# Loading the experts' weights from the next stage's sync program, and another order of TensorE's work in the second sweep

**Profile.** One profiled execution on the slowest core, in us unless ns is written; L12 is line 12 of the kernel. 1 busy time (PEld: TensorE's weight loads), 2 busy tenths in 40 slices (PEclk: granted clock), 3 DMA queues, 4 the chain that ended last, 5 costly groups with the idle time before them and its releaser, 6 DMA issues. The chain is left out here.

```text
span 1463.6 us, 26890 instructions
## 1 busy us (share of the span) xinstructions
PE 1237.1 (85%) x8404; PEld 1085.8 (74%) x8404; DVE 560.7 (38%) x2008; ACT 350.5 (24%) x952; POOL 887.9 (61%) x935
## 2 busy tenths in 40 slices
PE   4367888888888888828999999999999999249997
PEld 4245666666776666627899999999999998148886
DVE  5333545455554544321243334333333332041221
ACT  8001222221222223320012222222222234102221
POOL 2777777777777772047777777777777720014442
PEclk8567999999998999955779999999999999659999
DMA  7421122222222221043334443443443421824553
GB/s 245 116 53 51 51 59 57 52 58 56 54 56 58 56 52 26 12 144 99 99 93 124 127 132 112 132 129 111 129 129 111 129 65 55 265 101 152 186 182 101
DMA packets 86558, 147.12 MB, mean 101 GB/s; under 512 B 32561, under 2 KB 57084, under 8 KB 86368
## 3 DMA queue, kind: packets, MB, share of 16 engines
q0 software_dynamic: 37504, 102.29, 24.4%
q1 hardware_dynamic: 48992, 44.05, 9.3%
HBM read 120.38 MB, written 25.49 MB: 100 GB/s over the span
## 5 line engine op out<-in xcount | busy, mean ns | idle before, releaser
L511 POOL DMA_INDIRECT region<-h_table,src_now x392 | 392.4, 1001 | 142.0 <-issue 108.6
L511 POOL DMA_INDIRECT work<-g_table,src_now x392 | 385.1, 982 | 119.0 <-issue 113.8
L538 PE MATMUL ps<-work 128*128 128x128 f32 x784 | 159.7, 323 | 113.1 <-DMA work<-g_table,src_now 84.9
L545 PE MATMUL ps<-region 128*128 128x48 f32 x1568 | 218.4, 296 | 33.0 <-DVE region L616 23.9
L545 PEld LDWEIGHTS ps<-region 128*128 128x128 f32 x1568 | 209.6, 213 | 38.2 <-DVE region L616 24.3
L538 PEld LDWEIGHTS ps<-work 128*128 128x128 f32 x784 | 115.0, 205 | 155.9 <-DMA work<-g_table,src_now 106.4
L639 DVE TENSOR_TENSOR region<-region,ps 128x128 f32 x392 | 113.0, 288 | 236.0 <-PE ps L538 191.2
L818 PE MATMUL ps<-work 128*128 128x256 f32 x400 | 120.5, 456 | 2.6 <-ACT work L935 2.6
L1673 PE MATMUL ps<-region,work 128*128 x512 | 116.5, 381 | 0.0
L645 DVE TENSOR_TENSOR region<-region,ps 128x96 f32 x98 | 25.0, 255 | 225.1 <-PE ps L548 220.7
L1673 PEld LDWEIGHTS ps<-region,work 128*128 128x128 f32 x512 | 95.6, 192 | 11.9
(11 more groups left out here) (236 smaller groups left out, 1677.0 us busy)
## 6 DMA issues: line engine op xcount, KB each, us to landing
rows<-work SPq DMA_DIRECT2D x25, 512.0 KB
region<-in_Wd SPq DMA_DIRECT2D x8, 1024.0 KB, 11.9
work<-g_table,src_now POOLq DMA_INDIRECT x392, 2.5
region<-h_table,src_now POOLq DMA_INDIRECT x392, 2.8
work<-in_xT SPq DMA_DIRECT2D x5, 640.0 KB, 8.9
h_table<-work SPq DMA_DIRECT2D x25, 128.0 KB, 1.8
rows<-x SPq DMA_DIRECT2D x25, 128.0 KB
x<-in_x SPq DMA_DIRECT2D x4, 640.0 KB, 11.1
```

The lines of the kernel that those rows point to most:

```text
L511: g.indirect_dma_start(self.ring[:, j, :], None, self.table, bass.IndirectOffsetOnAxis(ap=self.m.src_now[:, j:j + 1], axis=0)).then_inc(se ...
L538: mm = pe.matmul(m.ps[:, k % 2, (j % SG) * P:(j % SG + 1) * P], self.ring[:, j, :], m.hot0[:, j % (2 * SG), :], start=True, stop=True)
L545: pe.matmul(m.ps[:, k % 2, c * GWIN:(c + 1) * GWIN], self.ring[:, j, c * P:(c + 1) * P], m.hot1[:, j, :], start=(j % SG == 0), stop=(j % S ...
```

**Old kernel.**

| what | value |
|---|---|
| time, median of 3 runs | 1460.92 us (1457.93 to 1464.46) |
| the profiled execution's own time | 1465.34 us |
| its span | 1463.6 us |
| TensorE (PE) busy | 1237.1 us, 85% of the span |
| VectorE (DVE) busy | 560.7 us, 38% |
| ScalarE (ACT) busy | 350.5 us, 24% |
| GpSimd (POOL) busy | 887.9 us, 61% |
| mean granted TensorE clock, share of 2.4 GHz | 0.878 |

**Computes.**

```python
# second graph layer: 16 relations, the sums go into a GRU cell
msg = h[edge_src] + relvectors[edge_rel]
red = jax.ops.segment_sum(msg, edge_dst, num_segments=h.shape[0])
return _gru_cell(red, h, w_ih, w_hh, b_ih, b_hh)
...
# second mixture: C = 256, HID = 1024, E = 8; Wd is (8, 1024, 256), float32
H = jax.nn.gelu(xf @ W1 + b1, approximate=False)
probs = jax.nn.softmax((H @ Wg + bg) / TEMP, axis=-1)
assign = jnp.argmax(probs, axis=-1)
for e in range(Wd.shape[0]):
    y = H @ Wd[e] + bd[e]
    sel = (assign == e)[:, None]
    out = out + jnp.where(sel, probs[:, e:e + 1] * y, 0.0)
...
x = x + _L1_gnn_ref(_layernorm(x, axis=-1), ..., src, dst, edge_type_16)
x = x + _L1_ffn_ref(_layernorm(x, axis=-1)[None], ...)[0]
```

**Patch.** The loads of Wd and bd move from the end of layer1's sync program, where they stand ahead of the wait for that stage's last stores, into a sync program of the route stage. In TensorE's turn of layer1 the relation matmuls move ahead of `sums(0)`, the small transpose of the logits goes behind `sums(0)` and the relation matmuls, and `sums(2)` moves into the cell, between the matmuls of the r and z gates and those of n.

```diff
--- before.py
+++ after.py
@@ -1183,11 +1183,6 @@
                 if sweep and not last_sweep(i):
                     s.indices(sp, i + 1, halves=1 if isinstance(i, int) and i == NIT - 2 else 2)
             turns(sp, turn, 5, tail=2)
-            sp.wait_ge(mix_step, 3 * NB)
-            for e in range(NE1):
-                sp.dma_start(m.Wd[:, e, :, :], io["Wd"][e].rearrange("(c p) d -> p c d", p=P)).then_inc(m.wd_in, 16)
-            sp.dma_start(m.bd, io["bd"].rearrange("(o e) d -> o e d", o=1).broadcast_to([P, NE1, D])
-                         ).then_inc(m.wd_in, 16)
             sp.wait_ge(stored, 32 * NB)
 
         @block.gpsimd
@@ -1252,13 +1247,6 @@
                         t = pe.transpose(m.ps[:, HIDA + k // 4, k % 4 * P:(k % 4 + 1) * P], m.H0[:, k, :], m.ident[:, :])
                         if k % 4 == 3:
                             t.then_inc(flipped, 1)
-                if sweep:
-                    s.sums(pe, 0)
-                if logit:
-                    pe.wait_ge(lt_done, ltready.reg)
-                    ltready.up()
-                    pe.matmul(m.ps[:, TURN, 3 * P:3 * P + NE1], m.lt[0:NE1, :], m.ident[0:NE1, 0:NE1],
-                              start=True, stop=True).then_inc(lb_task, 1)
                 if hid:
                     pe.wait_ge(evacuated, tready.reg)
                     tready.up()
@@ -1270,6 +1258,13 @@
                         mm = pe.matmul(m.ps[:, REL, (2 + c) * P:(3 + c) * P], m.rel[0:R16, c * P:(c + 1) * P],
                                        m.acc1[0:R16, 2, at(i - 2)], start=True, stop=True)
                     mm.then_inc(rel_task, 1)
+                if sweep:
+                    s.sums(pe, 0)
+                if logit:
+                    pe.wait_ge(lt_done, ltready.reg)
+                    ltready.up()
+                    pe.matmul(m.ps[:, TURN, 3 * P:3 * P + NE1], m.lt[0:NE1, :], m.ident[0:NE1, 0:NE1],
+                              start=True, stop=True).then_inc(lb_task, 1)
                 if hid:
                     for half in range(2):
                         if not first(i, 6):
@@ -1291,8 +1286,6 @@
                     t.then_inc(x_turned, 1)
                 if sweep:
                     s.sums(pe, 1)
-                if sweep and not last_sweep(i):
-                    s.sums(pe, 2)
                 if cell:
                     pe.wait_ge(red, red_in.reg)
                     red_in.up()
@@ -1309,6 +1302,9 @@
                                 mm = pe.matmul(m.ps[:, RZ, col], m.wih[:, f, col], m.acc1[:, f, at(i - 2)],
                                                start=False, stop=(f == 1))
                     mm.then_inc(rz_task, 1)
+                if sweep and not last_sweep(i):
+                    s.sums(pe, 2)
+                if cell:
                     if not first(i, 3):
                         pe.wait_ge(pre, n_free.reg)
                         n_free.up()
@@ -1502,6 +1498,13 @@
     def per_expert(r, n):
         return r.rearrange("p (o e) -> p o e", o=1).broadcast_to([P, n, NE1])
     with nc.Block() as block:
+        @block.sync
+        def _(sp):
+            for e in range(NE1):
+                sp.dma_start(m.Wd[:, e, :, :], io["Wd"][e].rearrange("(c p) d -> p c d", p=P)).then_inc(m.wd_in, 16)
+            sp.dma_start(m.bd, io["bd"].rearrange("(o e) d -> o e d", o=1).broadcast_to([P, NE1, D])
+                         ).then_inc(m.wd_in, 16)
+
         @block.vector
         def _(v):
             count = [0]
```

**Estimate beforehand.** The sync engine's issuing of nine 1 MB transfers was taken to hold layer1's end while nothing computes. 1460.9 - 18.6 for the stages' border + 1 for TensorE's order gave 1443 us, range 1438 to 1450.

**Effect.** The kernel now needs 1.5% less time.

The median fell from 1459.43 us (1457.76 to 1464.46, 4 runs) to 1437.46 us (1435.13 to 1440.62, 4 runs). The ratio is 0.9845, with a 95% interval of 0.9813 to 0.9878: about 22 us, or 1.5%, less. That is 0.5 us under the low end of the range that was given.

What follows compares the result with a forecast made beforehand.

Steps and rivals of the forecast that it cites:

- the main term: At the border from layer1 to route: with the loads moved, route starts near 1257.7 us instead of 1276.30, 18.6 us less.
- the order's term: TensorE's new order in layer1 brings next to nothing; waits at the pipeline's start give back 1 to 3 us, summed as 1.
- the weights would be whole with 5 us to spare: In route: the moved weights land near 1288 us, 5 us before TensorE starts on the experts near 1293.
- The waits of the relation matmuls: At layer1's pipeline start, TensorE may wait for VectorE's last add, some 0.7 us in four turns.
- the way to a slower kernel: Relation matmuls wait in all 25 layer1 turns, 0.9 us each, 22 us: 1465 us; slower by over 0.5% had chance 0.03.

**Why the prediction was right in the main term and missed the second.**

The forecast was 1443 us (1438 to 1450), from 1460.9 - 18.6 us for the border between the stages layer1 and route + 1 us for TensorE's order; 1437.46 was measured. Of the 5.5 us between them 1.5 are no part of the change: before's median stood at 1460.92 us after three runs and at 1459.43 after four. The border gave 0.8 us more than its term. The rest, 3.2 us by subtraction and so an estimate, is the order's term.

**The main cause of the measured 22 us is that the sync engine no longer issues nine transfers of 1 MB ahead of the end of layer1.** With the loads moved alone the kernel took 1443.60 us against 1464.11 of the kernel before on the same chip, ratio 0.9859 (0.9841 to 0.9878), and the gap from the last store's issue to route's first instruction shrank from 22.43 to 3.07 us. With only a third of the transfers moved (three of nine) it took 1455.23 us, and the gap was 13.1 us: route's first instruction again started 0.5 us behind the last issue, though six transfers still followed right behind the stores. The idle time is thus set by how long the sync engine is busy issuing.

The Trainium skill, "Perfetto Trace Analysis", section "DMA Instruction — HWDGE (DVE, Sync)", says that the sequencer is free for its next instruction only once all descriptors of a transfer have been generated, and that the movement of the data is not in that span. The trace agrees: the issue of bd, the last of the nine loads, held the sync engine for 2.92 us and landed 11.5 us after its start.

**The first term, 18.6 us for the stages' border, was right and 0.8 us too small.** It put route's start some 3.8 us behind the issue of the last store, with a 768 KB load's 5.2 us as the bound for when the stores land; it was 3.06 us. The DMA engines were busy with the stores until 1248.0, 2.3 us behind that issue. The trace shows 19.4 us gained.

**That the weights would be whole with 5 us to spare was right.** They landed at 1278.3 us, and the experts' first transposes started 5.9 us later, at 1284.22, having waited for the fetched rows of nodes as in the kernel before.

**The failed step was "the other order of TensorE's work should bring next to nothing", counted as 1 us lost.** With the order changed alone the kernel took 1456.91 us against 1464.11, ratio 0.9951 (0.9933 to 0.9969): 7.2 us gained. Beside the moved loads the order brought less, 3.8 us from the ratios of the loads alone and of the whole change built again (0.9859 and 0.9833, with intervals that overlap). The step argued that TensorE was busy in all 380 of 380 us and that the same matmuls are left. Both hold, and yet the time of those matmuls is not fixed: it depends on the granted clock, and on which matmuls stand side by side. Two effects of opposite sign were missed.

The first is the clock. A turn is one step of layer1's pipeline, and in the kernel before some turns take about 23.1 us and others 21.49. TensorE's timeline, of the kernel with only the loads moved, in which TensorE's order is that of before, around the fall in a long turn (L545 and L548 are the groups of sums, L1301 and L1304 the cell):

```profile
941.15 0.27 PE L548 MATMUL ps<-region 128*16 128x48 bf16 x4
941.34 2.12 PE L545 MATMUL ps<-region 128*128 128x48 f32 x16
943.40 0.33 PE L548 MATMUL ps<-region 128*16 128x48 bf16 x4
943.65 1.22 PE L1301 MATMUL ps<-hT,region 128*128 x4
944.67 1.06 PE L1304 MATMUL ps<-region 128*128 x4
```

The same kernel's windows of 1 us there (PE busy, granted clock, share of the DMA engines, GB/s):

```profile
942.00:943.00 1.00, 1.00 (x11) 1.00 0.43 131
943.00:944.00 1.00, 1.00 (x8) 0.53 0.00 0
944.00:945.00 1.00, 1.00 (x6) 0.50 0.55 135
...
946.00:947.00 1.00, 1.00 (x9) 0.77 0.35 82
```

The clock falls from 2.4 to 1.2 GHz (1.00 to 0.50) while TensorE has no idle time that the profile shows, at the end of two groups of 48-column matmuls that stand side by side (sums(1) and sums(2)), and returns some 3.4 us later, during the cell's 128-column matmuls; that costs 1.6 us of a turn, the whole difference between a long and a short one. With `sums(2)` between the cell's r, z and n matmuls no such stretch begins there. Those that are left begin behind `sums(0)`, on the hidden layer's matmuls. TensorE's timeline of the kernel after:

```profile
930.98 1.99 PE L545 MATMUL ps<-region 128*128 128x48 f32 x16
932.89 0.27 PE L548 MATMUL ps<-region 128*16 128x48 bf16 x4
933.09 0.38 PE L1266 MATMUL ps<-ident,region 8*128 8x8 f32 x2
933.40 5.46 PE L1275 MATMUL ps<-work,region 128*128 128x128 f32 x32
```

At full clock L1275's 32 take 3.8 us; here they took 5.46. Of the 18 turns between the first and the 19th store, 9 were long in before and 5 in after. That it is the place of `sums(2)` which does it was tested, against the loads moved alone (0.9859 of before, 9 long turns): with that one move added the kernel took 0.9798 (0.9775 to 0.9820) with 6 long turns, and none of the falls began at `sums(1)`; with the relations' move added instead it took 0.9952 (0.9934 to 0.9969) with 13, 8 of them at `sums(1)` and `sums(2)` as before and 5 behind `sums(0)`. So each move shifts the places of the falls: taking `sums(2)` away ends those at its old place, and those behind `sums(0)` rise from 1 to 5 or 6, and in all there are 3 or 4 fewer.

The Trainium skill, "TensorE: Matmul & The Clock Gate", section "What's actually happening", has the same two levels, 1.2 and 2.4 GHz, and says that they follow how busy the array has been of late. Its section "HAM oscillation — how this bites in real kernels" tells of the clock falling in waits in which the array is idle. The trace agrees on the levels; the fall above stands behind no idle time that the profile shows, though it models where matmuls end, so short gaps between them are not ruled out. What the chip counts in these 48-column matmuls, no run here shows.

The second is a cost at the joints. TensorE's timeline of a stretch at full clock, of the kernel with only the loads moved (L1247 are transposes, L1255 is the logits' small transpose, L1265 the relation matmuls, L1275 those of the hidden layer):

```profile
976.16 1.09 PE L1247 MATMUL ps<-ident,region 128*128 128x128 f32 x8
977.09 1.88 PE L545 MATMUL ps<-region 128*128 128x48 f32 x16
978.90 0.27 PE L548 MATMUL ps<-region 128*16 128x48 bf16 x4
979.10 0.38 PE L1255 MATMUL ps<-ident,region 8*128 8x8 f32 x2
979.34 0.69 PE L1265 MATMUL ps<-region 16*128 x4
979.96 0.71 PE L1275 MATMUL ps<-work,region 128*128 128x128 f32 x4
```

The same matmuls in the kernel after, where the relation matmuls are L1258 and the logits' transpose is L1266:

```profile
974.50 1.09 PE L1247 MATMUL ps<-ident,region 128*128 128x128 f32 x8
975.53 0.71 PE L1258 MATMUL ps<-region 16*128 x4
976.16 1.99 PE L545 MATMUL ps<-region 128*128 128x48 f32 x16
978.08 0.27 PE L548 MATMUL ps<-region 128*16 128x48 bf16 x4
978.27 0.38 PE L1266 MATMUL ps<-ident,region 8*128 8x8 f32 x2
978.59 1.60 PE L1275 MATMUL ps<-work,region 128*128 128x128 f32 x12
```

From the start of L1247 to that of L1275 it is 979.96 - 976.16 = 3.80 us in the old order and 978.59 - 974.50 = 4.09 in the new, which is the 0.29 us by which a short turn grew (21.49 to 21.78). In the old order the 8-row and the 16-row matmuls (L1255, L1265) stand side by side between matmuls of 128 rows; in the new one each stands alone. By the starts, the step from L1247 to what follows it takes 0.10 us more where that is the 16-row matmuls, the group of sums 0.11 more where it stands behind them, and the step behind the 8-row matmul 0.08 more: some 0.1 us at each of these changes of height. That the height is the cause, and not something else in which these matmuls differ, no run isolates; that the 0.29 us belong to the relations' and the logits' move is shown, as turns stayed at 21.49 us with `sums(2)` moved alone beside the loads. In 18 turns that is 5.2 us, nearly all that the clock gives back there: beside `sums(2)` in the cell the relations' move cost 5.1 us by the ratios (0.9833 against 0.9798), and without that 13.6 us (0.9952 against 0.9859), of which four more long turns are 6.4 and the joints again 5.2.

The Trainium skill, "TensorEngine Tiling (Array Packing)", section "Key Properties", says that changing the tiling mode drains TensorE. Whether matmuls of 8 and 16 rows do that here, no run shows.

So where in layer1 do the order's 7.2 us lie? From the first gather to the last store layer1 took 614.5, 615.2 and 615.0 us in the three traces with the old order and 608.5, 612.9 and 610.7 in the three with the whole new one: 4.2 us less on the mean. Most of it is ahead of the first store, while the pipeline fills: 142.1, 142.8 and 142.5 us became 138.1, 141.4 and 139.3. The clock is low there for long stretches, and less so in the new order: over the first 141 us of layer1 it was 0.65 in the kernel before and 0.68 in the kernel after. Which of the two moves does that, and why, was not asked. The traced executions are single ones, some well above their medians (before's 1465.34 us by 5.9, that of the order alone, 1461.05 us, by 4.1), so a few us between 4.2 and 7.2 stay open.

**The waits of the relation matmuls** for VectorE's last add were sized at some 0.7 us in four turns, and feared in all 25 as the way to a slower kernel. TensorE's waits of the kernel after, from 600 to 1230 us (in total, times, longest):

```profile
PE ps L1258 <- DVE region L648: 2.2, 3, 0.7
...
PE ps L1258 <- ACT work L1336: 0.7, 1, 0.7
```

Four waits and 2.9 us in all, as sized (the sum took 1); the way to a slower kernel did not come about.

**What to carry to other kernels.**

A transfer costs its issuing engine time, here 2.9 us for each MB once two were under way, and where that engine has to reach a stage's end, the issuing stands on the path although nothing waits for the data: put such loads at the head of the next stage, if that stage has work that needs neither the data nor their issuer. A full TensorE is not a fixed time: before calling a new order of the same matmuls neutral, compare the length of single turns, since the granted clock and the neighbours of small matmuls both move it. And take a change of order apart: here, beside the moved loads, one of its two moves alone was better by 5 us than both.

**What the runs showed of the hardware that was not expected.**

- The clock falls to half without any idle time of TensorE that the profile shows: in the old order 9 of 18 turns were long (22.9 to 23.1 us against 21.49), 9 and 10 in two other traces of that order; in the new order 5, 5 and 6. Each stretch at half clock lasted some 3.4 us and cost 1.6.
- Where two groups of sixteen 48-column instructions stood side by side, 8 of the 10 falls between 781 and 1190 us began at their end or right behind it. With other work between them none began there; those behind another such group rose from 1 or 2 to 5 or 6 of 18 turns, and the falls in all went down by a third or more.
- With a pair of 16-row matmuls and an 8-row matmul each by itself between 128-row matmuls, instead of side by side, a turn took 0.29 us more, some 0.1 us at each joint.
- The first two Wd issues of the kernel before took 0.7 to 0.8 us each, the later ones 2.9 to 3.3 us: eight took 18.50 us.
